# Attention and mixture layer on eight cores: PSUM scratch for VectorE, pooled values spread on GpSimd, another order of the work

### Which function is being tuned?

```python
mod = (silu(c) @ wmod).reshape(16, 6, 1, 256)
sa, ca, ga, sb, cb, gb = mod[:, 0..5]             # ga, gb kept away from zero
h = layernorm(x) * (1 + ca) + sa
x = x + ga * attention(h)     # 16 heads, 4 kv heads, 256 tokens; keys and values
                              # 0..127 pooled by 64, 128..255 kept; causal mask, softmax
h = layernorm(x) * (1 + cb) + sb
p = softmax(h @ w_router); top 4 of 128 experts, coefficients normalised
basis = silu(h @ w_gate) * (h @ w_up)             # 8 bases of 128
mixed = sum over the top experts of coefficient * (mix[expert] @ basis)
x = x + gb * (mixed @ w_down + silu(h @ shared_gate) * (h @ shared_up) @ shared_down)
```

### Which lines change?

Six things are changed at once. VectorE writes some intermediates to PSUM where they lay in SBUF (`upd`, `top8`, `rest`, a scratch of `product_127`). GpSimd writes the pooled values already masked, into a zeroed `vrep`, so that ScalarE's masking into `vpx` goes and the VectorE step reads PSUM, once for both batches. The third round of scores of batch 0 uses banks A2 and A3 in place of A3 and AO. The last tile's shared chunk, its transposes and its down projection are done in halves. The kv weights are loaded ahead of the second half of x, and the negated mean moves from VectorE to GpSimd. All engines' lists are in another order.

```diff
--- before.py
+++ after.py
...
-SCORE_PAIRS = [[(A2, A3), (A0, A1), (A3, AO), (A0, A1)], [(A0, A1), (A2, A0), (A1, A2), (A0, A1)]]
+SCORE_PAIRS = [[(A2, A3), (A0, A1), (A2, A3), (A0, A1)], [(A0, A1), (A2, A0), (A1, A2), (A0, A1)]]
...
 def inner_bank(i, lo):
 
-    return FM if i < 3 else A3 if lo else A1
+    return FM if i < 3 else (A1, A3, A2)[lo]
...
             load("small", small[:], small_in)
             load("x0", x[:, 0:2, :], x_tiles[0])
             load("mod0", wmod0[:], mod0_in)
+            load("kv", wkv_f[:], kv_in)
             load("x1", x[:, 2:4, :], x_tiles[1])
-            load("kv", wkv_f[:], kv_in)
...
+                gp.memset(vrep[:], 0.0).then_inc(S["vrep_zero"], 1)
...
             def pooled_value_columns():
 
                 gp.wait_ge(S["vps_ready"], 1)
-                for t in range(2):
-                    for b in range(B):
-                        for k in range(NP):
-                            ins = gp.tensor_copy(vrep[:, t, b, :, k, :], vps[:, t, b, k:k + 1].unsqueeze(2)
-                                                 .to_broadcast([P, 4, 16]))
+                gp.wait_ge(S["vrep_zero"], 1)
+                for s in range(2):
+                    half = slice(64 * s, 64 * s + 64)
+                    for t in range(2):
+                        for b in range(B):
+                            ins = gp.tensor_copy(vrep[half, t, b, :, :, 2 * t + s:12:4], vps[half, t, b, 0:NP].unsqueeze(1)
+                                                 .unsqueeze(3).to_broadcast([64, 4, NP, 3]))
+                    if s == 0:
+                        step(ins)
                 ins.then_inc(S["vrep_ready"], 1)
+                gp.wait_ge(S["vrep_ready"], 1)
...
+                gp.tensor_tensor(neg[:, c], mv[:, i, 0:1], mone[:], ALU.mult).then_inc(S["f_neg"], 1)
...
             inverse_std(0)
             inverse_std(1)
             turned_queries(0)
+            pooled_value_columns()
             even_rows()
-            pooled_value_columns()
             low_gu(0)
-            low_wo(0)
-            normalise(0, 0)
             pooled_value_copies(0)
             rows_127()
             pooled_value_copies(1)
+            normalise(0, 0)
+            low_wo(0)
             normalise(0, 1)
             ln2(0)
             low_wo(1)
+            ln2(1)
             low_gu(1)
-            ln2(1)
             low_gu(2)
-            normalise(1, 0)
             low_gu(3)
             low_gu(4)
+            normalise(1, 0)
+            ln2(2)
...
                         pe.wait_ge(S["exp_done"], 8 * b + n)
                     elif b == 0 and bank == A3:
                         pe.wait_ge(S["q127_read"], 1)
-                    elif b == 0 and bank == AO:
-                        pe.wait_ge(S["vpx_ready"], B)
                     pe.matmul(ps[:, bank, 0:2 * NK], id16[:], mask16[:].rearrange("p s k -> p (s k)"), start=True, stop=True)
...
+            def shared_half(a):
+
+                n = place(NT - 1, 0) + a
+                pe.wait_ge(S["chunk_done"], n - 2)
+                u, c = (NT - 1) % 2, slice(P * a, P * a + P)
+                for h in range(2):
+                    wh, wl = [w[:, 0, h, :].rearrange("p (g n) -> p g n", g=2)[:, :, c] for w in (wgu_h, wgu_l)]
+                    ins = mm3(ps[:, CHUNK_BANKS[slot(n)], :].rearrange("p (g n) -> p g n", g=2)[:, :, c],
+                              fh[u][:, h, :], fl[u][:, h, :], wh, wl, h == 0, h == 1)
+                ins.then_inc(S["gu_ps"], 1)
+
...
-                    pe.wait_ge(S["chunk_done"], NCH * NT)
-
-                    pe.wait_ge(S["pT_ready"], 4 * B)
+                    pe.wait_ge(S["chunk_done"], NCH * NT + lo - 1)
+                    if lo == 1:
+
+                        pe.wait_ge(S["pT_ready"], 4 * B)
+                    else:
+
+                        pe.wait_ge(S["x_mid"], B)
...
             keep_busy(15)
             keep_busy(1)
             keep_busy(1)
-            keep_busy(1)
             modulation_attention()
             to_features(0)
+            keep_busy(1)
             modulation_attention_T()
             keep_busy(1)
             keep_busy(1)
             keep_busy(1)
             to_features(1)
+            project_kv(0)
+            project_kv(1)
             keep_busy(1)
-            keep_busy(1)
-            project_kv(0)
             to_features(2)
-            project_kv(1)
-            project_kv(2)
             pool_columns(0)
             to_features(3)
+            keep_busy(1)
+            project_kv(2)
             project_q(0)
+            pool_columns(1)
             pool_values()
-            pool_columns(1)
-            project_kv(3)
-            pooled_keys_T()
-            pooled_values_T()
             modulation_rows()
             query_127()
+            pooled_values_T()
+            pooled_keys_T()
+            project_kv(3)
             queries_T(0)
+            keys_T(0)
             query_127_T()
-            keys_T(0)
             turn_back()
+            pooled_value_rows()
             modulation_T()
-            pooled_value_rows()
             scores(0, 0)
             score_difference()
+            project_q(1)
             scores(0, 1)
-            project_q(1)
             scores(0, 2)
+            first_rows()
+            scores(0, 3)
+            queries_T(1)
             pooled_T(0, 0)
-            scores(0, 3)
+            spread_rows(0)
             probs_T(0, 0, 0)
-            first_rows()
-            queries_T(1)
+            spread_rows(1)
             probs_T(0, 0, 1)
             pooled_T(0, 1)
-            spread_rows(0)
+            probs_T(0, 1, 0)
             keys_T(1)
-            probs_T(0, 1, 0)
             values(0, 0)
+            probs_T(0, 1, 1)
+            f_features(0)
             scores(1, 0)
...
             f_chunk(3, 4)
-            f_inner_T(2)
-            f_chunk(3, 0)
+            shared_half(0)
+            shared_half(1)
             f_down(2)
             f_inner_T(3, 0, 1)
-            f_inner_T(3, 1, 3)
+            f_inner_T(3, 1, 2)
+            f_inner_T(3, 2, 3)
             f_down(3, 0, 1)
-            f_down(3, 1, 3)
+            f_down(3, 1, 2)
+            f_down(3, 2, 3)
...
-            def pooled_values(b):
+            def pooled_values():
 
                 act.wait_ge(S["vp_rep_ps"], B)
-                act.wait_ge(LD["tab"], 16)
-                for g in range(HKV):
-                    c = slice(DH * g, DH * g + DH)
-                    ins = act.activation(vpx[:, b, c], ps[:, AO, VC * b + DH * g:VC * b + DH * g + DH], ACT.Copy,
-                                         scale=tab[:, C_VMASK + g:C_VMASK + g + 1])
-                ins.then_inc(S["vpx_ready"], 1)
-                act.wait_ge(S["vpx_ready"], b + 1)
-                act.copy(vph[:, b, :], vpx[:, b, :]).then_inc(S["vph_ready"], 1)
+                act.copy(vph[:], ps[:, AO, :].rearrange("p (b c) -> p b c", b=B)).then_inc(S["vph_ready"], 1)
...
+            def shared_half(a):
+                n, c = place(NT - 1, 0) + a, slice(P * a, P * a + P)
+                act.wait_ge(S["gu_ps"], n + 1)
+                act.activation(th[slot(n)][:, c], ps[:, CHUNK_BANKS[slot(n)], c], ACT.Tanh, scale=0.5).then_inc(S["th_ready"], 1)
+
...
             hidden(0)
             hidden(1)
             keys_and_values(0)
+            keys_and_values(1)
             hidden(2)
-            keys_and_values(1)
+            keys_and_values(2)
             hidden(3)
-            keys_and_values(2)
             semantic_q(0)
             pooled_value_rows_out()
-            high_wo(0)
             pooled_key_rows()
-            keys_and_values(3)
-            pooled_keys()
             modulation_rows_out()
             rows_of_127()
+            high_wo(0)
+            keys_and_values(3)
             low_q(0)
+            pooled_keys()
             split_k(0)
             high_gu(0)
-            pooled_values(0)
+            high_wo(1)
+            pooled_values()
+            exps_127()
             exps(0, 0)
+            high_gu(1)
+            semantic_q(1)
             exps(0, 1)
             exps(0, 2)
             exps(0, 3)
...
+            rows_out()
             exps(0, 4)
             exps(0, 5)
+            low_q(1)
             split_pooled(0, 0)
-            split_probs(0, 0, 0)
             exps(0, 6)
             exps(0, 7)
-            rows_out()
-            low_q(1)
+            split_probs(0, 0, 0)
+            split_probs(0, 0, 1)
             split_pooled(0, 1)
-            split_probs(0, 0, 1)
-            high_wo(1)
+            high_gu(2)
+            split_probs(0, 1, 0)
             split_k(1)
-            high_gu(1)
-            split_probs(0, 1, 0)
+            f_scaled(0)
             split_out(0, 0)
...
+            shared_half(0)
+            shared_half(1)
             f_inner(3, 0, 1)
-            f_inner(3, 1, 3)
+            f_inner(3, 1, 2)
+            f_inner(3, 2, 3)
...
-            def pooled_value_parts(b):
-
```

(206 more changed lines are left out.)

144 lines of the change are left out of this document (63 added, 81 removed).

### What did one profiled run look like?

One profiled execution on the slowest core, in us unless ns is written; L12 is line 12 of the kernel. 1 busy time (PEld: TensorE's weight loads), 2 busy tenths in 40 slices (PEclk: granted clock), 3 DMA queues, 4 the chain that ended last, 5 costly groups with the idle time before them and its releaser, 6 DMA issues.

```text
span 108.2 us, 1892 instructions; the slowest of 8 cores (105.9 to 108.2 us)
## 1 busy us (share of the span) xinstructions
PE 97.1 (90%) x576; PEld 67.0 (62%) x576; DVE 73.5 (68%) x246; ACT 59.7 (55%) x191; POOL 56.1 (52%) x87
## 2 busy tenths in 40 slices
PE   5997899969996749997999999999999999999870
PEld 2343544426752537664688987686998886888650
DVE  0256577739789880746876599967597679659952
ACT  4100832366996694899997896865306552314120
POOL 5031100059497999269699989890006600573420
PEclk9999999999999995999999999999999999999999
DMA  2999999999946000000000000000000000001111
GB/s 38 172 273 351 267 269 224 298 391 318 315 188 157 38 0 0 6 0 0 0 3 6 0 0 0 0 0 6 0 6 0 0 0 0 0 0 48 48 51 51
DMA packets 4018, 9.54 MB, mean 88 GB/s; under 512 B 420, under 2 KB 2088, under 8 KB 3880
## 3 DMA queue, kind: packets, MB, share of 16 engines
q1 hardware_dynamic: 4008, 9.42, 29.7%
HBM read 8.89 MB, written 0.53 MB: 87 GB/s over the span
## 4 chain that ended last, share of the span: by engine, by line
PE 54%; DMA 14%; DVE 12%; issue 6%; SPq 5%; ACT 4%; POOL 2%; DVEq 0%; POOLq 0%
DMA wo<-in_wo 14%; PE ps L474 9%; PE ps L476 8%; PE ps L475 8%; SPq L257 5%; PE ps L699 4%; PE ps L711 4%; PE ps L736 4%; DVE wmod L1544 3%; PE ps L664 3%; DVE vpm L1419 2%; PE ps L740 2%; DVE wmod L1534 2%; PE ps L774 2%; PE ps L694 2%
## 5 line engine op out<-in xcount | busy, mean ns | idle before, releaser
L474 PE MATMUL ps<-wgu_h,fh 128*128 128x512 f32 x40 | 17.1, 427 | 0.1
L476 PE MATMUL ps<-wgu_h,fl 128*128 128x512 f32 x40 | 15.8, 395 | 0.0
L475 PE MATMUL ps<-wgu_l,fh 128*128 128x512 f32 x40 | 15.7, 392 | 0.0
L1125 ACT ACTIVATE wmod<-ps 128x256 f32<-128x256 f32 x20 | 7.7, 385 | 12.1 <-PE ps L476 12.0
L325 POOL TENSOR_TENSOR wgu_l<-wgu_in,wgu_h 128x1024 fp32r<-128x1024 f32 x5 | 12.1, 2423 | 1.6 <-ACT wgu_h L960 1.6
L1024 ACT ACTIVATE probs<-ps,nmax 128x130 f32<-128x130 f32 x32 | 11.5, 376 | 0.8 <-DVE nmax L1447 0.8
L1544 DVE SCALAR_TENSOR_TENSOR wmod<-wmod,w,ps 128x128 f32<-128x128 f32 x32 | 9.7, 345 | 0.6
L1534 DVE SCALAR_TENSOR_TENSOR wmod<-wmod,ps 128x256 f32<-128x256 f32 x20 | 8.2, 412 | 1.1 <-ACT wmod L1125 1.0
L484 PE MATMUL ps<-zero 128*128 128x512 bf16 x23 | 7.8, 503 | 1.3 <-POOL zero L305 1.3
L474 PEld LDWEIGHTS ps<-wgu_h,fh 128*128 128x128 f32 x40 | 7.5, 188 | 1.9 <-DVE wmod L1544 0.5
L476 PEld LDWEIGHTS ps<-wgu_h,fl 128*128 128x128 f32 x40 | 7.5, 188 | 1.7
(11 more groups left out here) (216 smaller groups left out, 254.3 us busy)
## 6 DMA issues: line engine op xcount, KB each, us to landing
wgu_in<-in_wgu SPq DMA_DIRECT2D x5, 512.0 KB, 17.1
wq<-in_q SPq DMA_DIRECT2D x2, 512.0 KB, 10.1
wmod<-in_mod SPq DMA_DIRECT2D x1, 1024.0 KB, 14.0
wo<-in_wo SPq DMA_DIRECT2D x2, 512.0 KB, 15.8
x<-in_x SPq DMA_DIRECT2D x2, 256.0 KB, 5.3
wmod<-in_mod SPq DMA_DIRECT2D x1, 512.0 KB, 5.8
wkv<-in_kv SPq DMA_DIRECT2D x1, 512.0 KB, 7.9
gates<-gates_rows SPq DMA_DIRECT2D x2, 256.0 KB, 3.5
```

The source lines that it names most:

```text
L474: pe.matmul(out_, lh, rh, start=start, stop=False)
L475: pe.matmul(out_, lh, rl, start=False, stop=False)
L476: return pe.matmul(out_, ll, rh, start=False, stop=stop)
L1125: act.activation(th[slot(n)], ps[:, CHUNK_BANKS[slot(n)], 0:256], ACT.Tanh, scale=0.5).then_inc(S["th_ready"], 1)
```

### How fast was the old version?

| | before |
|---|---|
| median time (range) | 111.02 us (110.6 to 111.94) |
| time of the profiled execution | 110.02 us |
| its span on the slowest core | 108.2 us (cores 105.9 to 108.2) |
| TensorE busy | 97.1 us (90%) |
| VectorE busy | 73.5 us (68%) |
| ScalarE busy | 59.7 us (55%) |
| GpSimd busy | 56.1 us (52%) |
| DMA read, mean rate | 8.89 MB, 87 GB/s |

### What did the forecast say?

TensorE never rests for long from 50 us, so when it gets that far and the tail set the end. Gains 1.0 + 1.8 + 0.5 + 0.2 less 0.5 make 3.0 us: 111.0 to 108.0 us, range 105.6 to 110.4.

### What happened to the run time?

The edit saved 3.3% of the run time.

| | before | after |
|---|---|---|
| median time (range) | 111.16 us (110.55 to 111.94) | 107.46 us (106.49 to 108.06) |
| ratio, with its 95% interval | | 0.967 (0.961 to 0.973) |
| time of the profiled execution | 110.02 us | 107.38 us |
| its span on the slowest core | 108.2 us (cores 105.9 to 108.2) | 105.1 us (cores 101.9 to 105.1) |
| TensorE, VectorE, ScalarE, GpSimd busy, slowest core | 97.1, 73.5, 59.7, 56.1 us | 95.3, 72.4, 58.0, 56.2 us |

The kernel is 3.3% faster, about 3.7 us. The chip is in a slower state in some executions, in which the cores of one die run at a lower clock; such executions, and those over 1.5% above a kernel's fastest, are left out of every ratio here and kept in the medians.

What follows compares the result with a forecast made beforehand.

Steps and rivals of the forecast that it cites:

- The PSUM step: Additions of upd, 1,071 ns each, get shorter in PSUM but lie mostly off the path: 0.2 us gained for one.
- The wait for krows: Around 23 us TensorE waits 0.96 us for the krows copy; moving ScalarE's wo cast behind that copy gains 1.0 us.
- the early kv weights: At the start, loading kv ahead of x delays the second statistics: a cost of 0.5 us.
- The middle: From 30 to 50 us, waits for vpx and before the first rows go, one vpm step replaces two: 1.8 us gained.
- The forecast's brake: In batch 0, GpSimd's last normalising, 2.04 us from 41.99, comes hardly earlier, as rT and vpj precede the first.
- The lost clock: From 30 to 50 us TensorE's mean clock is 0.86; counted with the removed waits as up to 4 us.
- The tail: At the end, halves let TensorE's last transposes follow VectorE sooner, with one more set of small steps: 0.5 us gained.
- The strongest way to end slower: GpSimd delays first probabilities by 3 us, TensorE idles, its clock falls longer: 113.5 us; slower by over 2% had chance 0.07.

### Why the forecast came out right, and which of its terms did not

The forecast was 108.0 us and faster; the kernel took 107.46 us where the one before took 111.16, a ratio of 0.967 (0.961 to 0.973). Its direction and size hold, but the size in part by luck: one term was far too small, one cost didn't show in this order, and the others had roughly the right size. Below, "cores at full clock" are those with a mean granted clock of 0.99 or more; their median span was 106.3 us before and 102.6 us after.

**The main cause.** The gain needs two things at once: an order that feeds TensorE earlier, and code that keeps VectorE and ScalarE from losing what this order wins. The largest piece of that code is VectorE's intermediates in PSUM, which this order's long subtractions on GpSimd would hold up in SBUF. With the new code in the old order the kernel took 109.31 us, 0.993 (0.988 to 0.999) of the kernel before, and 105.0 us on the cores at full clock; with the kv weights loaded early as well it took 111.12 us, 1.003 (0.996 to 1.010), and 105.8. With the new order, the kv weights early and the old code it took 110.99 us against 110.62 on the medians, with executions from 108.71 to 111.28 us and no interval; its cores at full clock took 105.9 us against 106.2. So on those cores the code alone brings 1.3 us, the order with the early load 0.3 us, and both together 3.7 us. Taking the kernel after and putting `upd`, `top8` and `rest` back in SBUF gave 110.16 us, 0.991 (0.986 to 0.997): of 3.3% only 0.9% is left. The order's front alone (up to the first scores) with the new code gave 107.78 us, 0.976 (0.970 to 0.981).

**The PSUM step was put at 0.2 us, as lying off the path for the most part.** This is the step that failed. Undone, it costs 2.7 us on the median (110.16 against 107.46) and 1.7 us on cores at full clock (104.3 against 102.6 us); the rest goes with 59% of the cores at a mean clock under 0.985, against 25%. The forecast priced one of the additions of `upd`, which took 1,071 ns before, and left out the router's `coef` step, which took only 288 ns before although both its inputs lay in SBUF. The new order puts both beside GpSimd's subtractions of 2.4 us each. There, with the tensors in SBUF, `x<-x,upd` takes 1,242 ns and `coef` 797 ns on core 1; with them in PSUM they take 420 and 284 ns. TensorE waits for this: 1.0 us for `coef` on six cores and 0.3 us on two, where it waits for it on none with the tensors in PSUM. What the change of place alone is worth in the old order wasn't measured; with all the other new code it gives 1.3 us there. That the long steps are waits, and not slow work, is seen in their ends: `coef` ended at 51.74 us and the one-column `den` step, 2.23 us long, at 54.00 us, while subtractions of GpSimd ended at 51.58 and 53.99. The Trainium skill, page "SBUF — State Buffer", section "Who interferes with whom", states that a VectorE instruction with two inputs in SBUF contends with a GpSimd instruction that reads SBUF, through a port pair that one of them holds exclusively, and that one with at most one such input, outside VectorE's two-port modes, doesn't contend; by that rule, the trace agrees: with `rest` in PSUM `coef` has one input in SBUF and takes 0.28 us at the same place, in the midst of GpSimd's subtractions from 46.81 to 56.24 us.

**The wait for krows was put at 1.0 us, and the early kv weights at 0.5 us against it.** The first term names a real wait and has about its size: 0.96 us before TensorE's krows matmul on the slowest core (0.6 us on the mean of the cores), none after. With ScalarE's first cast of the output weights alone put ahead again, TensorE waited there on five of eight cores, the first mask of the scores came 0.8 us later (26.9 against 26.1 us, mean of eight cores), and the cores at full clock took 103.9 us, 1.3 us more. The ratio of that kernel, 0.973 (0.960 to 0.985), doesn't part the two. The front as a whole gave more: the first mask comes 1.7 us earlier on the mean (27.8 to 26.1 us). Of that, 0.5 us is won before the first projection of the queries (16.1 to 15.6 us), ahead of anything that the krows wait could move, and 1.2 us between it and the mask, where the krows wait lay. With the new code, the front of the new order took the cores at full clock from 105.8 to 103.5 us. The forecast looked only at the wait that the rows showed at 23 us and not at what the new lists do before it. The cost of the kv load is real in the old order, where TensorE waited 1.82 us for its first features and the ratio was 1.003 with that load early and 0.993 with it late. It isn't seen in the new one: with that load put behind x again the kernel took 107.15 us, 0.971 (0.957 to 0.985), the cores at full clock 102.9 us, and the first mask came at the same 26.1 us.

**The middle was put at 1.8 us.** The clock of 0.86 belongs to the row of 38 to 50 us, and not to 30 to 50 us as the forecast has it; up to 38 us the same core ran at 1.00. Each wait that was named is gone: 0.90 us for vpx, 1.47 us before the first rows, and the two `vpm` steps (1,594 ns each on core 1) are one of 0.73 us. `first_rows` runs at 33.43 us and not at 39.83. The waits are partly replaced: on core 0 TensorE now waits 0.9 us for qT, 0.7 us for GpSimd's normalised probabilities, and 0.6 us for pT. Its waits between 30 and 50 us add up to 2.8 us on the mean of the cores where they were 3.9. Between the first mask and the last turned probabilities of batch 0 there are 17.5 us where there were 18.5, so one microsecond was gained in this stretch. The order behind the front is worth 0.9 us (103.5 to 102.6 us). The forecast's brake, that GpSimd's last normalising would hardly come earlier, was right as to this stretch: it came 1.60 us earlier on the slowest cores (40.39 against 41.99), where the first mask had come 1.9 us earlier (26.29 against 28.18). That masking by ScalarE matters in the new order is seen with the new order and the old code, where TensorE waits 1.34 to 1.38 us ahead of a round of scores and 0.3 us in the kernel after; the masked pooled values weren't put back alone.

**The lost clock was counted among what the middle could give back; on the slowest core it wasn't recovered.** The clock between 38 and 50 us is 0.86 on the slowest core of the trace of either kernel. On core 7 of the kernel after, in stretches of 2 us:

```profile
36.00:38.00 2.00, 1.12 (x9) 0.81 (x8) 1.26 (x3) 2.00 (x12) 2.00 (x3) 1.00 0.00 0
38.00:40.00 2.00, 1.45 (x11) 1.04 (x9) 1.74 (x7) 1.44 (x7) 2.00 (x2) 1.00 0.04 8
40.00:42.00 2.00, 1.06 (x8) 0.66 (x7) 1.38 (x6) 1.74 (x3) 2.00 (x4) 1.00 0.00 0
42.00:44.00 2.00, 2.00 (x8) 0.41 (x6) 0.11 (x2) 1.40 (x4) 1.92 (x6) 0.54 0.01 4
44.00:46.00 2.00, 2.00 (x12) 1.74 (x11) 0.00 (x0) 0.71 (x2) 2.00 (x3) 0.61 0.00 0
```

Behind three stretches in which TensorE was busy for 1.12, 1.45 and 1.06 of 2 us, it runs near the lower of its two levels (1.2 against 2.4 GHz) for most of 4 us. Core 0 of the same execution was busy for the same 1.12, 1.45 and 1.06 us in these stretches and kept its full clock in the next:

```profile
42.00:44.00 2.00, 2.00 (x14) 1.11 (x13) 0.00 (x0) 1.51 (x4) 1.92 (x6) 1.00 0.02 4
```

So these busy times alone don't tell which core loses its clock, and what does stays open. What changed is how many cores do this: 45% of the cores of the kernel before had a mean clock under 0.985 (46 executions; 35 to 48% by series), and 25% of the kernel after (6 executions). With eight cores that is still two on the mean, and in each of the six executions such a core was the slowest (104.3 to 106.1 us of span), and not one at full clock (102.6).

**The tail was put at 0.5 us.** It gave 0.7 us in the traces: from the last tile's `mixed` step to its last addition there are 3.71 us after and 4.39 before, and again 4.39 with the last chunk, the transposes and the down projection whole. On the cores at full clock that kernel took 104.0 us, 1.4 us more than the kernel after; its ratio, 0.977 (0.961 to 0.993), doesn't part the two.

The pieces don't add up to the whole: undone one by one, the tensors in PSUM, the place of the cast and the tail cost 1.7, 1.3 and 1.4 us on the cores at full clock, 4.4 us in all without the rest of the order, and the whole change is worth 3.7.

**The strongest way to end slower was that GpSimd delays the first probabilities until TensorE idles.** The delay came, the idling hardly. On core 0 the scores begin 2.1 us earlier, and yet GpSimd starts its first normalising at 35.42 us where it did at 34.52, and TensorE turns the first probabilities at 37.79 against 37.70 us. TensorE has `first_rows` to do in between now, and waits 0.67 us for normalised probabilities and 0.27 us for the pooled ones. With `upd`, `top8` and `rest` in SBUF the latter wait is 0.8 us on every core, which is that mechanism at a small size.

What stays open: single edits of the new order were tried for one cast and one load only, and which of the calls ahead of the first projection of the queries wins the half microsecond there isn't settled. Nor was each of `upd`, `top8` and `rest` moved by itself, or the masking of the pooled values and the banks of the third round put back alone in the new order. That the order alone gives almost nothing rests on 13 cores at full clock, since its six times differ by more than the gain in question.

### What carries over to other kernels?

Before reading a VectorE step's worth from its duration, look at what GpSimd runs at the same time and what it will run there in the new order: a step with two SBUF inputs can last as long as GpSimd's instruction, whatever its own size. Putting one of the inputs in PSUM, where a matmul left it or a bank was free, took such a step from 797 to 284 ns. A reordering and the code that goes with it should be costed together: on the cores at full clock the order alone was worth 0.3 us here, the code alone 1.3 us, and both 3.7 us.

With eight cores and the slowest as the metric, read the share of cores whose clock fell beside the mean: here it went from 45% to 25%, and the slowest core still ran at 0.86 between 38 and 50 us. It doesn't follow the time either: with only the front in the new order it was 65%, and the kernel took 107.78 us. The median span of the cores at full clock parted kernels that the ratio of a few executions couldn't.

### What was not expected of the hardware?

- A step of one column, `den`, lasted 2.23 us beside a GpSimd subtraction of 2.46 us, and `sm`, of 16 columns and in SBUF in both kernels, rose from 897 to 1,594 ns on core 1:

```profile
L1434 DVE TENSOR_TENSOR sm<-sm 128x16 f32<-128x16 f32 x1 | 1.6, 1594 | 0.0
```

- The `take` copy of four columns from SBUF took 272 ns in the new order and 159 ns in the kernel before; from PSUM it took 151 ns (means on core 1).
- Neither a faster front nor fewer waits kept the clock of the slowest core up: it fell to 0.54 and 0.61 in two stretches of 2 us after as it fell to 0.56 and 0.59 before. A core with the same busy time in the three stretches before them kept 1.00.
